# A three-layer GRU over a graph: node-major tile steps replaced by a feature-major pass over all nodes and a slot per edge

**Profile.** One profiled execution on the slowest core, in us unless ns is written; L12 is line 12 of the kernel. 1 busy time (PEld: TensorE's weight loads), 2 busy tenths in 40 slices (PEclk: granted clock), 3 DMA queues, 4 the chain that ended last, 5 costly groups with the idle time before them and its releaser, 6 DMA issues. The chain is left out here.

```text
span 10751.9 us, 219220 instructions
## 1 busy us (share of the span) xinstructions
PE 7932.7 (74%) x38862; PEld 6084.8 (57%) x39008; DVE 6893.1 (64%) x30907; ACT 4008.4 (37%) x11236; POOL 6982.2 (65%) x7705
## 2 busy tenths in 40 slices
PE   4889998998999866655666640587777765555999
PEld 3766666666666555333454320466666652555898
DVE  3445664665577798768997659643345553566777
ACT  0223432443355433115432117423223332333677
POOL 3356557655777676771476766776578867888454
PEclk5768995997799855568755555579769995777999
DMA  3464443443455422795323876459646663565332
GB/s 101 144 131 113 114 98 102 116 114 92 127 151 153 115 50 57 142 134 150 94 50 85 143 122 204 125 135 132 116 118 159 158 180 98 138 136 130 100 100 92
DMA packets 1525979, 1295.62 MB, mean 121 GB/s; under 512 B 457369, under 2 KB 1448390, under 8 KB 1525197
## 3 DMA queue, kind: packets, MB, share of 16 engines
q1 hardware_dynamic: 1242060, 866.29, 27.2%
q0 software_dynamic: 170752, 318.95, 20.3%
q10 hardware_dynamic: 112896, 107.63, 2.9%
HBM read 811.61 MB, written 482.21 MB: 120 GB/s over the span
## 5 line engine op out<-in xcount | busy, mean ns | idle before, releaser
L925 POOL DMA_INDIRECT G_agg<-table_agg,G_ids x1176 | 1244.3, 1058 | 652.2 <-PE G_t L1136 356.9
L589 PE MATMUL S_acc<-S_msg,S_sel 128*128 128x128 f32 x2000 | 757.0, 481 | 613.5 <-DMA S_msg<-table_ha,S_ids 469.9
L925 POOL DMA_INDIRECT C_agg<-table_agg,C_ids x784 | 915.8, 1168 | 314.6 <-issue 199.7
L925 POOL DMA_INDIRECT M_sm<-table_gsum,M_ids x784 | 857.3, 1094 | 323.2 <-issue 217.4
L589 PEld LDWEIGHTS S_acc<-S_msg,S_sel 128*128 128x128 f32 x2000 | 494.8, 307 | 858.4 <-issue 780.0
L1146 PE MATMUL G_g<-wc,G_hT 128*128 128x384 f32 x2352 | 956.7, 489 | 8.2 <-issue 0.7
L1147 PE MATMUL G_g<-whh,G_hT 128*128 128x384 f32 x2352 | 954.6, 488 | 0.0
L526 POOL DMA_INDIRECT S_msg<-table_ha,S_ids x600 | 600.2, 1000 | 440.4 <-DVE S_ids L510 331.2
L1556 PE MATMUL M_acc<-M_out,ones 128*128 128x256 f32 (+1 forms) x784 | 439.5, 660 | 454.3 <-ACT M_sq L1542 453.7
L717 POOL DMA_INDIRECT A_msg<-table_gtab,A_ids x400 | 404.4, 1011 | 526.0 <-DVE A_idd L746 339.4
L512 DVE TENSOR_SCALAR S_sel<-targets,lists 128x128 f32 (+1 forms) x1000 | 291.7, 292 | 680.9 <-PE S_acc L594 659.3
(11 more groups left out here) (299 smaller groups left out, 25620.9 us busy)
## 6 DMA issues: line engine op xcount, KB each, us to landing
table_agg<-S_out SPq DMA_DIRECT2D x1000, 64.0 KB
M_tb<-table_gtab SPq DMA_DIRECT2D x392, 140.0 KB
G_h<-table_ha SPq DMA_DIRECT2D x392, 128.0 KB
table_gtab<-G_po ACTq DMA_DIRECT2D x196, 140.0 KB
table_gtab<-T_po ACTq DMA_DIRECT2D x196, 140.0 KB
table_gsum<-A_out SPq DMA_DIRECT2D x400, 68.0 KB, 1.6
table_ha<-T_po ACTq DMA_DIRECT2D x196, 128.0 KB
table_hb<-G_out SPq DMA_DIRECT2D x196, 128.0 KB
```

Of the source, the lines that this page charges most:

```text
L589: pe.matmul(acc[j % 4][:, 0:total], sel[j][:, :], msg[j][:, :], start=True, stop=False)
L925: pool.indirect_dma_start(out=self.buf[j][:, i, :], out_offset=None, in_=self.table, in_offset=bass.IndirectOffsetOnAxis(ap=self.ids[j][:, ...
```

**Old kernel.**

| what | value |
|---|---|
| median of 3 runs | 10754.19 us |
| profiled execution | 10753.71 us |
| its span | 10751.9 us |
| TensorE busy | 7932.7 us, 74% |
| VectorE busy | 6893.1 us, 64% |
| ScalarE busy | 4008.4 us, 37% |
| GpSimd busy | 6982.2 us, 65% |

**Reference program.**

```python
def gru_cell(m, h, w_ih, w_hh, b_ih, b_hh):
    gi = m @ w_ih.T + b_ih
    gh = h @ w_hh.T + b_hh
    ir, iz, inn = jnp.split(gi, 3, axis=-1)
    hr, hz, hn = jnp.split(gh, 3, axis=-1)
    r = jax.nn.sigmoid(ir + hr)
    z = jax.nn.sigmoid(iz + hz)
    n = jnp.tanh(inn + r * hn)
    return (1.0 - z) * n + z * h
...
h = x @ lin_w.T + lin_b                       # x: 50000 x 128, f32
src, dst = (edge_index[0], edge_index[1])     # 25000 edges, sorted by dst
for i in range(weight.shape[0]):              # 3 layers
    m = h @ weight[i]
    agg = jax.ops.segment_sum(m[src], dst, num_segments=n_nodes)
    h = gru_cell(agg, h, w_ih, w_hh, b_ih, b_hh)
...
# then: x1 = layer norm of (h + x); two attention layers with batch norm and ELU,
# two edge convolutions, a max aggregation, and a feed-forward block
```

**Change tried.** The seven stages become five. `prepare_slots` makes index lists and a row of flags, one for each edge, that say whether it has the same target as the edge before. `main_chain` (`P1`) runs the whole GRU for every node as if it had no in-edges, three layers in one stage, feature-major, 98 steps of 512 nodes, with the norm and projection behind; meanwhile GpSimd builds a list `where` that points a node with in-edges to its last edge slot. Then `compact_gru` runs once a layer (`K0`, `K1`, `K2`) over 25600 edge slots in 50 steps of 512: it gathers the source rows, transposes them, forms running sums along the slots by a scan, and updates the target's state in that slot. `K2` scatters the normalised rows and the projections of nodes with in-edges over those of `P1`. `compact_gru` has a first and a last variant. The attention `A1` now loads `place_f`, as `S0` did.

```diff
 
+G4 = 4 * P
+GN = NP // G4
+ET = -(-E // (G4 * 10)) * 40
+EP = ET * P
+EG = EP // G4
+EU = 10
+WIDE = 224
...
+                                        ("b_hh", 0), ("b_hh", D), ("b_hh", 2 * D))):
+            loads.append((bcol[:, i:i + 1], A[name][0:1, lo:lo + D].rearrange("o p -> p o")))
         n_loads = len(loads)
...
         @block.sync
         def _(sp):
+            if places:
+                for i in range(2):
+                    sp.dma_start(C.place_f[:, :, i, :],
+                                 C.edge_sums.rearrange("(s p j) d -> p s j d", p=P, j=2)[:, :, i, ED + 1:EW],
+                                 allow_slow_non_contiguous=True).then_inc(places_in, 16)
             store_tiles(sp, n_turns, result, out, copied, put)
+            if places:
+                sp.wait_ge(places_in, 32)
 
         @block.vector
...
+        def _(sp):
+            sp.dma_start(row[:, :], A["dst_r"]).then_inc(loaded, 16)
+            sp.dma_start(prv[:, :], A["prv_r"]).then_inc(loaded, 16)
+            sp.dma_start(dst[:, :], A["dst_t"]).then_inc(loaded, 16)
+            sp.dma_start(nxt[:, :], A["nxt_t"]).then_inc(loaded, 16)
+            sp.dma_start(C.src_t[:, :], A["src_t"]).then_inc(kept, 16)
+            sp.dma_start(C.dst_t[:, :], A["dst_t"]).then_inc(kept, 16)
+            sp.wait_ge(numbered, 2)
+            sp.dma_start(where.rearrange("(p c) o -> p (c o)", p=P), nodes[:, :]).then_inc(kept, 16)
+            sp.wait_ge(matched, 1)
+            sp.dma_start(cont_row.rearrange("o (p c) -> p (o c)", p=P), same[:, :]).then_inc(stored, 16)
+            sp.wait_ge(stored, 16)
+            sp.dma_start(C.cont[:, :], cont_row[0:1, :].partition_broadcast(P)).then_inc(spread, 16)
+            sp.wait_ge(spread, 16)
+            sp.wait_ge(kept, 48)
+
...
+            dve.wait_ge(loaded, 64)
+            dve.tensor_tensor(same[:, :], row[:, :], prv[:, :], ALU.is_equal).then_inc(matched, 1)
+            link = Link(dve, own, 3)
+            link.begin(0)
+            link(dve.tensor_tensor(ends[:, :], dst[:, :], nxt[:, :], ALU.not_equal))
+            link(dve.scalar_tensor_tensor(out=put[:, :], in0=dst[:, :], scalar=-OUTSIDE, in1=ends[:, :], op0=ALU.add, op1=ALU.mult))
+            link(dve.tensor_scalar(C.put_t[:, :], put[:, :], OUTSIDE, None, ALU.add))
...
+def group_rows(table, s, width):
+
+    return table[bass.ds(s * G4, G4), 0:width].rearrange("(p j) d -> p j d", j=4)
...
+def main_chain(nc, C, name, xT_in, h_out, x_out, g_out, where):
...
+        two = lambda n, shape=(P, G4): [st.sb(f"{n}{i}", list(shape)) for i in range(2)]
+        xT = [st.sb(f"xT{i}", [P, G4]) for i in range(7)]
+        hT = [two(f"hT{i}_") for i in range(4)]
...
+        r_ps, z_ps, t0_ps, t1_ps, t2_ps, c_ps = (st.bank(n) for n in ("r_ps", "z_ps", "t0", "t1", "t2", "c_ps"))
+        n_ps = [st.bank(f"n{i}") for i in range(2)]
...
+        def _(sp):
+            def load(k, j):
+                wait(sp, joined, U * k + j - 6)
+                sp.dma_start(xT[j % 7][:, :], xT_in[:, bass.ds((U * k + j) * G4, G4)]).then_inc(loaded[j % 7], 16)
+
+            def store_h(i):
...
+                    sp.wait_ge(t0_out, turns0.made(f"h{i}", s))
+                    sp.dma_start(group_rows(h_out[i], s, D), hn[i][j % 2][:, :, :]).then_inc(h_stored[i][j % 2], 16)
+                return store
+
+            def store_x(k, j):
+                sp.wait_ge(scaled, U * k + j + 1)
+                sp.dma_start(group_rows(x_out, U * k + j, D), xn[j % 2][:, :, :]).then_inc(x_stored[j % 2], 16)
+
+            def store_g(k, j):
+                s = U * k + j
+                sp.wait_ge(t0_out, turns0.made("gat", s))
+                sp.dma_start(group_rows(g_out, s, GX), po[j % 2][:, :, :]).then_inc(g_stored[j % 2], 16)
+
+            pipeline(sp, GN // U, U, (8, load), (5, store_h(0)), (4, store_h(1)), (1, store_x), (3, store_h(2)), (0, store_g))
...
+        @block.tensor
+        def _(pe):
+            def lin(k, j):
+                s = U * k + j
+                pe.wait_ge(loaded[j % 7], 16 * (2 * k + j // 7 + 1))
+                wait(pe, t1_out, turns1.free("lin", s))
+                pe.matmul(t1_ps[:, :], C.lin[:, :], xT[j % 7][:, :], start=True, stop=True).then_inc(t1_made, 1)
+
+            def gate(i):
+                def part(k, j):
+                    s = U * k + j
+                    if i == 0:
+                        pe.wait_ge(t1_out, turns1.made("lin", s))
+                    else:
+                        pe.wait_ge(updated[i - 1], s + 1)
+                    h = hT[i][j % 2][:, :]
+                    wait(pe, r_out, gates.free(f"g{i}", s))
+                    pe.matmul(r_ps[:, :], C.whh[:, 0:D], h, start=True, stop=True).then_inc(r_made, 1)
+                    wait(pe, z_out, gates.free(f"g{i}", s))
+                    pe.matmul(z_ps[:, :], C.whh[:, D:2 * D], h, start=True, stop=True).then_inc(z_made, 1)
+                    wait(pe, n_out, cands.free(f"g{i}", s))
+                    pe.matmul(n_ps[cands.bank(f"g{i}", j)][:, :], C.whh[:, 2 * D:3 * D], h, start=True, stop=True).then_inc(n_made, 1)
+                    wait(pe, t0_out, turns0.free(f"h{i}", s))
+                    for a in range(4):
+                        last = pe.transpose(t0_ps[:, a * P:(a + 1) * P], hT[i][j % 2][:, a * P:(a + 1) * P], C.ident[:, :])
+                    last.then_inc(t0_made, 1)
+                return part
...
+                s = U * k + j
+                pe.wait_ge(joined, s + 1)
+                wait(pe, scaled, s)
+                for a in range(4):
+                    last = pe.matmul(c_ps[:, a * P:(a + 1) * P], hT[3][j % 2][:, a * P:(a + 1) * P], C.center[:, :], start=True, stop=True)
...
+                pe.wait_ge(scaled, s + 1)
+                wait(pe, t1_out, turns1.free("x1T", s))
+                for a in range(4):
+                    last = pe.transpose(t1_ps[:, a * P:(a + 1) * P], xn[j % 2][:, a, :], C.ident[:, :])
+                last.then_inc(t1_made, 1)
...
+                wait(pe, t0_out, turns0.free("gat", s))
+                for a in range(4):
+                    last = pe.matmul((t2_ps, t0_ps)[a // 2][:, (a % 2) * (D + 8):(a % 2 + 1) * (D + 8)],
+                                     x1T[j % 2][:, a * P:(a + 1) * P], C.gat[:, 0, :], start=True, stop=True)
+                last.then_inc(t0_made, 1)
...
+            pipeline(pe, GN // U, U, (6, lin), (5, gate(0)), (4, gate(1)), (3, gate(2)), (2, center), (1, turn), (0, gat))
...
+        def _(act):
+            def take(k, j):
+                s = U * k + j
+                act.wait_ge(t1_made, turns1.made("lin", s))
+                wait(act, updated[0], s - 1)
+                act.activation(hT[0][j % 2][:, :], t1_ps[:, :], ACT.Identity, bias=C.col[:, 0:1]).then_inc(t1_out, 1)
...
+                def part(k, j):
+                    s, g = U * k + j, f"g{i}"
+                    act.wait_ge(r_made, gates.made(g, s))
+                    wait(act, n_out, cands.free(g, s))
+                    act.activation(r[cands.bank(g, j)][:, :], r_ps[:, :], ACT.Sigmoid, bias=C.col[:, 1:2]).then_inc(r_out, 1)
+                    act.wait_ge(z_made, gates.made(g, s))
+                    wait(act, updated[i], s - 1)
+                    act.activation(z[i][j % 2][:, :], z_ps[:, :], ACT.Sigmoid, bias=C.col[:, 2:3]).then_inc(z_out, 1)
+                    act.wait_ge(t0_made, turns0.made(f"h{i}", s))
+                    wait(act, h_stored[i][j % 2], 16 * (U // 2 * k + j // 2))
+                    act.activation(hn[i][j % 2][:, :, :], t0_ps[:, :].rearrange("p (a d) -> p a d", a=4), ACT.Copy).then_inc(t0_out, 1)
+                    act.wait_ge(n_out, cands.made(g, s))
+                    act.activation(c[i][j % 2][:, :], c[i][j % 2][:, :], ACT.Tanh, bias=C.col[:, 3:4]).then_inc(tanh_out, 1)
+                return part
...
+            def square(k, j):
+                s = U * k + j
+                act.wait_ge(centered, s + 1)
+                wait(act, reduced, s - 1)
+                act.activation(sq[j % 2][:, :, :], c_ps[:, :].rearrange("p (a d) -> p a d", a=4), ACT.Square).then_inc(squared, 1)
+
+            def copy(k, j):
+                s = U * k + j
+                act.wait_ge(t1_made, turns1.made("x1T", s))
+                act.activation(x1T[j % 2][:, :], t1_ps[:, :], ACT.Copy).then_inc(t1_out, 1)
+
+            def put(k, j):
+                s = U * k + j
+                act.wait_ge(t0_made, turns0.made("gat", s))
+                wait(act, g_stored[j % 2], 16 * (U // 2 * k + j // 2))
+                for i, bank in enumerate((t2_ps, t0_ps)):
+                    v, o = bank[:, 0:2 * (D + 8)].rearrange("p (a c) -> p a c", a=2), po[j % 2][:, 2 * i:2 * i + 2, :]
+                    act.activation(o[:, :, HEADS:GT].rearrange("p a (h f) -> p a h f", h=HEADS)[:, :, :, 0:FH],
+                                   v[:, :, 0:D].rearrange("p a (h f) -> p a h f", h=HEADS), ACT.Copy)
+                    act.activation(o[:, :, GT:GX], v[:, :, D:D + 4], ACT.Copy)
```

(331 more changed lines are left out.)

256 lines of the change are left out of this document (251 added, 5 removed).

**Estimate beforehand.** Barriers put every stage on the path; GpSimd's transfers bound the first and last slot stages, VectorE the middle, no engine the fused pass. 1370, 595, 355, 925 and 80 us sum to 3325 for 3291 us: 10790 us, range 10540 to 11080.

**Outcome.** Change in run time: +1.0%.

The kernel takes 10860.01 us (median of 4 runs, 10851.69 to 10862.62) against 10751.51 us for the kernel before in the same runs: ratio 1.0101, 95% interval 1.0083 to 1.0118. It is slower by about 108 us, where 10790 us was forecast, in a range from 10540 to 11080 us.

A forecast was written before the change was run, and what follows sets the result against it.

The forecast's parts named there:

- That the change would end a little slower: Whole kernel: new stages sum to 3325 us for 3291 us, giving 10790 us; slower by over 0.2% had chance 0.50.
- the last slot stage and the three engines of the fused pass eat the gain: Reason for little won: last layer's scatters and the fused pass's three engines use up what the node-major gathers give back.
- The fused pass: 1370 us forecast: Pass over all nodes: 98 steps at 13.5 us, 1323 us, with filling 1370 us.
- no engine leads: Fused pass, each step: VectorE 10.4 us, ScalarE about 11.4 us, TensorE some 10.6 us, step put at 13.5 us.
- the order in which ScalarE and VectorE wait for each other sets the step: Fused pass: one layer's tanh waits for VectorE's blend, which stands behind another layer's update; step put at 13.5 us.
- TensorE's count in the forecast: Fused pass: ten matmuls of 512 columns and 24 small ones a step, some 10.6 us at the full clock.
- the wait that the forecast named: Fused pass: the tanh of one layer waits for VectorE's blend; no separate size given.
- The first slot stage: 595 us forecast: First edge stage: GpSimd issues eight indirect transfers a step at 1.3 us, about 11.3 us a step, 50 steps, with filling.
- The middle slot stage: 355 us forecast: Middle edge stage: four transfers a step, VectorE sets the step with the wait for tanh, some 6.6 us, 50 steps.
- a scan put at 1.92 us: Middle edge stage, VectorE: a scan of four times the 128 elements that took 0.480 us, part of the 6.6 us step.
- The last slot stage: 925 us forecast: Last edge stage: GpSimd's twelve transfers, small copies and the 0.72 us root, about 18.2 us a step, 50 steps, with filling.
- Setup: 80 us forecast: Slot lists and further setup ahead of the attention add 80 us.

**Why the prediction was right, and which terms of it were off.**

**The main cause.** The change is 1.0% slower because what it wins in the work on all nodes it pays again, and a little more, in the stages that run once for each edge slot. The pass over all nodes takes 1335 us where its predecessors took 2453 us, 1118 us less. The three slot stages take 2023 us where the sums over edges took 838 us, 1185 us more. Setup adds 30 us and the first attention 9 us. That indirect transfers, and not the computing, pace the first and the last slot stage is shown by the runs that keep the computing and take transfers away: with the x rows of the first slot stage loaded plainly instead of by four gathers a step, the kernel took 10618 us, 1.2% faster than before the change; with half of the scatters of the last slot stage left out it took 10588 us. The computing has a price too. With its x rows loaded plainly the first slot stage still takes 391 us, from its memset to that of the next stage, and TensorE is busy from 1450 to 1750 us without a gap; the middle one takes 341 us; the last one, with its source rows loaded plainly and deeper buffers, 699 us. Added up from these separate runs that is 1431 us, still 593 us more than the sums over edges took.

**That the change would end a little slower** was the likelier side of the forecast, since the new stages summed to 3325 us for 3291 us. They measured 3388 us. The reason it gave, that the last slot stage and the three engines of the fused pass eat the gain, holds for the first half; the fused pass itself is where the gain is. Its errors partly cancel: the fused pass, the middle slot stage and the setup were put 35, 14 and 50 us too long, the first and the last slot stage 39 and 123 us too short, and the attention's 9 us were left out. So 36 us more was forecast and 108 us came, and the sign, given a chance of 0.50, was in part luck.

**The fused pass: 1370 us forecast, 1335 us measured.** The forecast put a step at 13.5 us; the trace shows 13.0 us, one step from the start of ScalarE's copy of the first state at 699.66 us to the next at 712.67 us, and 13.2 us on average between 209.6 and 1331.8 us. It said that no engine leads and that the order in which ScalarE and VectorE wait for each other sets the step. That no engine leads stands, against what the trace first suggests. TensorE's row is 94% busy in this stage (window, its length, then the busy us of TensorE, its weight loads, VectorE, ScalarE and GpSimd, and TensorE's granted clock):

```profile
200.00:1300.00 1100.00, 1038.20 (x4329) 608.37 (x4328) 825.62 (x1252) 826.68 (x1749) 523.87 (x702) 1.00 0.39 123
```

TensorE's count in the forecast, 10.6 us a step, was too small: a matmul of 512 columns in float32 stands in the trace as two records and starts 0.86 us after the one before it, which makes 12.4 us. Yet without twelve of its transposes a step the pass took 1358 us, no less. The Trainium skill, "Perfetto Trace Analysis", section "Identifying the Most-Contended Engine", says that matmul busy time is not a good measure of how close a kernel is to its roofline. No run here measures a roofline; what this run adds is that 94% busy did not make TensorE the engine that paces the stage. What holds the step is read from the trace and not shown by a run: a chain across three engines, of which the wait that the forecast named is the smaller part. VectorE sits idle for 2.88 us of a step until the first candidate matmul (252.7 us in 83 such waits from 200 to 1300 us), which comes behind a projection that waits for ScalarE's copy out of the one bank that both use. ScalarE's tanh waits for VectorE's blend for 95.4 us in 167 waits of that stretch; without the transposes this wait grew to 196.1 us, and VectorE's stayed, at 268.6 us. Whether that bank is the link to mend was not run.

**The first slot stage: 595 us forecast, 634 us measured.** The mechanism was right: GpSimd issues a transfer every 1.30 us, eight a step. A step takes 11.9 us on average where 11.3 us was put down, by the index copy that each of the 50 steps starts with (first and last start):

```profile
L2445 POOL COPY K_xid<-dst_t x50: 188/200/718, 1412.7 to 1994.0; 128x4 int32 x30, 128x4 int32<-128x4 int32 x20
```

50 steps are 593 us, and the other 41 us go into filling and emptying the pipeline and the barrier, for which 30 us were put down.

**The middle slot stage: 355 us forecast, 341 us measured, and that it came so near is luck.** The forecast had VectorE set the step, with a scan put at 1.92 us. The scan takes 1.27 us, and VectorE, the third number behind the length of the window, is far from filled, while TensorE, the first, nearly is:

```profile
2100.00:2350.00 250.00, 241.21 (x784) 121.33 (x783) 181.87 (x236) 96.47 (x157) 175.97 (x196) 1.00 0.57 166
```

GpSimd goes from one step's first transfer to the next's in 6.2 and 6.5 us there (2202.69, 2208.92 and 2215.43 us) with four transfers at 1.3 us and an index copy, and so has no time left either. Which of the two sets the step was not run.

**The last slot stage: 925 us forecast, 1048 us measured. This is the term that was mis-sized.** The forecast counted GpSimd's work alone, 18.2 us a step. The trace shows 20.0 us, and where it goes, in the timelines of the kernel after (start us, duration us, idle time before and what ended it). GpSimd first, from one step's last scatter to the next step's first:

```profile
2912.64 0.97 POOL L2480 DMA_INDIRECT table_gtab<-K_po,K_put_id  x1 [0.30 <-issue]
2913.60 0.21 POOL L2446 COPY K_ids<-from_t 128x4 int32 x1
2914.80 1.07 POOL L2457 DMA_INDIRECT K_msg<-table_h,K_ids  x1 [0.99 <-POOL K_ids L2446]
...
2919.81 0.22 POOL L2466 TENSOR_SCALAR K_rstd<-K_ss 128x4 f32<-128x4 f32 x1
2920.11 1.45 POOL L2468 TENSOR_TENSOR K_rstd<-K_rstd,minus_half 128x4 f32<-128x4 f32 x1
2921.55 0.61 POOL L2473 COPY K_put_id<-put_t 128x4 int32 x1
2923.61 1.10 POOL L2480 DMA_INDIRECT table_x<-K_xn,K_put_id  x1 [1.46 <-ACT K_po L2627]
```

and VectorE in the same step:

```profile
2915.01 0.69 DVE L2684 TENSOR_TENSOR K_xn<-K_c_ps,K_rstd 128x512 f32<-128x512 f32 x1 [11.34 <-DMA table_gtab<-K_po,K_put_id]
```

VectorE waits 11.34 us to write the normalised rows, because its buffer is one of two and a scatter still reads it. The last scatter's issue ends at 2913.61 us; it has landed at 2915.01 us, 1.4 us later. From there scale, transpose, copy and projection take until the next scatter starts at 2923.61 us, 8.6 us, and the eight scatters of a step are issued in 10.1 us. These add up to the 20.1 us of this step. The rows scaled here are those of the next step: what the scatter waits for is the projection of its own step, which by the program stands behind the next step's transposes in TensorE's order and shares a bank with them. GpSimd's own work, with gathers, root and index copies in the gap between the scatters, is nearly as long, and longer than the 18.2 us of the forecast: 19.4 us a step where the buffers were made deeper, from one index copy to the next.

```profile
2802.76 0.18 POOL L2473 COPY K_put_id<-put_t 128x4 int32 x1
...
2822.24 0.18 POOL L2473 COPY K_put_id<-put_t 128x4 int32 x1
...
2841.59 0.18 POOL L2473 COPY K_put_id<-put_t 128x4 int32 x1
```

Both limits stand side by side, so that taking away one shows little: with a plain load in place of the gathers the kernel took 10831 us, 29 us less than with the change; with five-deep buffers alone it took 10769 us, a ratio of 1.0032; with both it took 10502 us, 358 us less. With the deeper buffers alone the stage took 973 us, so that of the 123 us that the forecast lacks 75 us go to the wait for the buffers, and the remaining 48 us to what GpSimd does by itself and to filling. The step that failed in the forecast is chiefly that it looked for what fills GpSimd and not for what a scatter holds: a buffer that is written again only after the transfer has landed.

**Setup: 80 us forecast, 30 us measured**, and 9 us in the attention that the forecast left out.

**What to carry to other kernels.**

A change that replaces dense passes by work on a list has to be costed in indirect transfers for each step of the list: here one of 128 rows cost GpSimd 1.28 to 1.30 us, gather or scatter, with rows of 512 or 560 bytes, and eight or twelve a step decided two stages, while TensorE did a step of the first of them in 7.3 us when four of the eight were gone. Where an engine is filled and a chain through its buffers is as long, neither the busy share nor the longest wait names the limit; break both in one run, and each alone, before a verdict. And read a pipeline's last steps: those of the last slot stage had no gathers and were as long as the others, which pointed to the chain and away from the issue before any run.

**What the runs showed of the hardware that was not expected.**

Small operations of GpSimd were slower beside VectorE's. In the kernel after, the index copy (128x4) in the last slot stage took 0.61 us when it started at 2901.92 us, 0.13 us into a VectorE addition of two tiles in SBUF, and ended 0.05 us behind it; with five-deep buffers, when VectorE was idle or read PSUM, it took 0.18 us, and the power took 1.04 us and not 1.37 to 1.45. The Trainium skill, "SBUF — State Buffer", section "Who interferes with whom", says that a VectorE instruction with two inputs in SBUF contends with a GpSimd instruction that reads SBUF; these rows agree, though no run took that one overlap away alone.

The granted clock of TensorE went with how the transfers let it work. It was 0.69 from 2500 to 3300 us, in the last slot stage with the change, and 0.88 from 2500 to 3000 us with the plain load of source rows and the deeper buffers; 0.86 from 1450 to 2000 us in the first slot stage, and 1.00 (2.4 GHz) from 1450 to 1750 us with the plain load of x rows, where TensorE had no gap. Ahead of the fall stands idle time, as in the timeline of TensorE in the last slot stage of the kernel after:

```profile
2915.85 2.05 PE L2551 MATMUL K_c_ps<-center,K_out 128*128 128x128 f32 x8 [9.27 <-DVE K_xn L2684]
2917.69 1.06 PE L2559 MATMUL K_t_ps<-ident,K_xn 128*128 128x128 f32 x4
```

After 9.27 us without work the eight centring matmuls took 2.05 us, as at 1.2 GHz; in the fused pass, at 2.4 GHz, the same eight took 1.06 us:

```profile
708.50 1.06 PE L2171 MATMUL P_c_ps<-center,P_hT 128*128 128x128 f32 x8
```

In the last slot stage they lie in the chain from one scatter to the next, so the wait for landing lengthened the chain that it is part of, here by about 1 us in the centring. How much of the gain of the runs came by the clock was not taken apart.
